# The last group of the second product by quarter products, and places of their own for three residuals

## The diff under test

Position 7 moves from `PLAIN` to `BY_QUARTERS`, so it uses the 112 matmuls of 256 columns with the sums on DVE and the rounding in place on ACT. The residuals of positions 5, 6 and 7 get places in room that positions 3 and 4 have left, so their loads wait for quarter products and not for stores; the order of transfers that SP issues is written out anew, with the last fetches and loads ahead of where they stood.

```diff
--- before.py
+++ after.py
@@ -112,9 +112,10 @@
 
 SECOND_UNCHECKED = 2
 ORDER = (LAST, 3, 0, 1, 2, 5, 6, 7)
-BY_QUARTERS = (2, 3, 4, 5, 6)
-PLAIN = (0, 1, 7)
+BY_QUARTERS = (2, 3, 4, 5, 6, 7)
+PLAIN = (0, 1)
 HALF_F = FT // 2
+FIRST_OWN = 5
 QUARTER_BANKS = ((0, 1, 2), (4, 5, 6))
 TAKEN = 5
 FIRST_BANK = (0, 1, 2, 3, 0, 1, 6, 4, 5, 2, 3, 0, 1, 6, 4, 5)
@@ -248,11 +249,12 @@
         last_tiles = FT - len(HELD)
         last_keep = part(0, last_tiles * GTOK).rearrange("p (f t) -> p f t", f=last_tiles)
 
-        xb_pair = [part(at, KT * GTOK).rearrange("p (k t) -> p k t", k=KT)
-                   for at in (last_tiles * GTOK, 0)]
+        slot_1, slot_2 = keep_at + keep_words, keep_at + 2 * keep_words
+        xb_at = ([last_tiles * GTOK, 0, last_tiles * GTOK, 0, last_tiles * GTOK]
+                 + [slot_1 + 2 * KT * GTOK, slot_1 + 3 * KT * GTOK, slot_2])
 
         def xb(n):
-            return xb_pair[n % 2]
+            return part(xb_at[n], KT * GTOK).rearrange("p (k t) -> p k t", k=KT)
 
         quarter_words = keep_words // QUARTERS
         assert KT * GTOK == quarter_words and last_tiles * GTOK == 3 * quarter_words
@@ -461,7 +463,8 @@
         y_acc = sem("y_acc")
         y_half = sem("y_half")
         y_ready = sem("y_ready")
-        xb_landed = [[sem(f"xb_landed{n}_{k}") for k in range(KT)] for n in range(2)]
+        xb_landed = [[sem(f"xb_landed{n}_{k}") for k in range(KT)]
+                     for n in range(2 + GROUPS - FIRST_OWN)]
         xb_begun = sem("xb_begun")
         xb_ready = sem("xb_ready")
         y_stored = [sem(f"y_stored{k}") for k in range(KT)]
@@ -471,6 +474,9 @@
         xTk_v = xT.rearrange("(k p) (g t) -> g k p t", p=P, t=GTOK)
         w1_v = w1.rearrange("(i a p) d -> i p a d", a=4, p=P)
         w2_v = w2.rearrange("(i p) f -> i p f", p=P)
+
+        def landed_of(n):
+            return xb_landed[n % 2 if n < FIRST_OWN else 2 + n - FIRST_OWN]
 
         def load_flag(engine):
             return engine.value_load(redo_flag[:, :], min_val=0, max_val=P)
@@ -572,6 +578,9 @@
                     nc.sync.dma_start(spill[s, :, n * piece:(n + 1) * piece],
                                       keep_flat[:, at:at + piece]).then_inc(spilled[n], 16)
 
+            def quarters_to(g):
+                return BY_QUARTERS.index(ORDER.index(g)) + 1
+
             def fetch(k):
                 s, n = k // QUARTERS, k % QUARTERS
                 if k < 2:
@@ -582,7 +591,7 @@
                     sp.wait_ge(own_ready, 2 * len(OWN))
                 else:
 
-                    sp.wait_ge(quarter_made, 7 if k < 2 + 2 * QUARTERS else 14)
+                    sp.wait_ge(quarter_made, 7 * quarters_to(0 if k < 2 + 2 * QUARTERS else 1))
                 sp.wait_ge(spilled[n], 16 * SPILL)
                 if s > 0:
                     sp.wait_ge(fetched[n], 16 * s)
@@ -596,10 +605,12 @@
 
             def load_again(n):
 
+                if n >= FIRST_OWN:
+                    sp.wait_ge(quarter_made, 7 * (quarters_to(1) if n < GROUPS - 1 else quarters_to(2)))
                 for d in range(KT):
-                    if n > 1:
+                    if 1 < n < FIRST_OWN:
                         sp.wait_ge(y_stored[d], (n - 1) * 16)
-                    nc.sync.dma_start(xb(n)[:, d], xTk_v[tokens(ORDER[n]), d]).then_inc(xb_landed[n % 2][d], 16)
+                    nc.sync.dma_start(xb(n)[:, d], xTk_v[tokens(ORDER[n]), d]).then_inc(landed_of(n)[d], 16)
 
 
             sp.wait_ge(acc_ready, GROUPS * PAIRS)
@@ -608,15 +619,32 @@
             sp.wait_ge(relu_ready, 1)
             sp.wait_ge(own_ready, 1)
             load_again(1)
-            fetches = {0: (2, 3), 1: (4, 5), 2: (6, 7), 3: (8,), 4: (9,), 5: (10, 11)}
             fetch(0)
             fetch(1)
-            for n in range(GROUPS):
-                store(n)
-                if n + 2 < GROUPS:
-                    load_again(n + 2)
-                for k in fetches.get(n, ()):
-                    fetch(k)
+            store(0)
+            load_again(2)
+            fetch(2)
+            fetch(3)
+            store(1)
+            load_again(3)
+            fetch(4)
+            fetch(5)
+            store(2)
+            load_again(4)
+            fetch(6)
+            fetch(7)
+            store(3)
+            load_again(5)
+            fetch(8)
+            fetch(9)
+            load_again(6)
+            store(4)
+            fetch(10)
+            fetch(11)
+            load_again(7)
+            store(5)
+            store(6)
+            store(7)
             for d in range(KT):
                 sp.wait_ge(y_stored[d], 16 * GROUPS)
 
@@ -657,7 +685,7 @@
             pool.wait_ge(scales2_ready, 1)
             for n in range(GROUPS):
                 for d in range(KT):
-                    pool.wait_ge(xb_landed[n % 2][d], n // 2 * 16 + 16)
+                    pool.wait_ge(landed_of(n)[d], n // 2 * 16 + 16 if n < FIRST_OWN else 16)
                     nc.gpsimd.tensor_scalar(xb(n)[:, d], xb(n)[:, d], bq2[:, d:d + 1], None,
                                             ALU.add).then_inc(xb_ready, 1)
 
@@ -1034,10 +1062,7 @@
                     for d in range(KT - 1):
                         if f == 0:
 
-                            if g == len(PLAIN) - 1:
-
-                                pe.wait_ge(y_ready, Y_RING + (BY_QUARTERS[-2] + 1) * KT)
-                            elif g > 0:
+                            if g > 0:
                                 pe.wait_ge(y_ready, Y_RING + PLAIN[g - 1] * KT + d + 1)
                         second_product(g, f, d)
                 pe.wait_ge(y_half, g + 1)
@@ -1438,8 +1463,6 @@
             whole_pairs(1, 2, PAIRS)
             for i in range(2, len(BY_QUARTERS)):
                 whole_pairs(i, 0, PAIRS)
-            for f in (2, 6, 10, 14):
-                ring_pair(2, f)
 
 
         @block.vector
@@ -1994,17 +2017,10 @@
                 take(i, 5, 1, 1, chain_at, quarter_taken)
                 if more:
                     sum_1(i + 1)
-                else:
-                    ring_pair(2, OWN[0])
                 take(i, 6, 0, 1, other_at, y_ready)
                 if more:
                     sum_2(i + 1)
-                else:
-                    ring_pair(2, OWN[1])
                 take(i, 7, 1, 0, chain_at, y_ready)
-            ring_pair(2, OWN[2])
-            ring_pair(2, OWN[3])
-            output(2, range(KT), last=True)
 
 
 def kernel(**inputs):
```

## The program it belongs to

```python
h = jax.nn.relu(quant_linear(x, w1, b1))        # 512 -> 2048
return quant_linear(h, w2, b2)                  # 2048 -> 512
...
xq, s_in = quant_act_uint8(x)                   # one scale for the whole tensor
wq, s_w = quant_weight_int8_perchannel(w)
bq = quant_bias_int32(b, s_in, s_w)
return jnp.einsum('btd,fd->btf', xq, wq) + bq
...
x = x + _L0_ffn_ref(_L0_cond_ref(x, cond_1024, ...), ...)
```

## The kernel as it stood

| | before |
|---|---|
| median of 3 runs | 477.6 us (477.08 to 477.7) |
| the profiled execution's own time | 477.68 us |
| its span | 475.9 us |
| TensorE busy | 466.0 us, 98% of the span |
| DVE busy | 328.8 us, 69% |
| ACT busy | 251.1 us, 53% |
| POOL busy | 98.6 us, 21% |
| matmuls of line 1072 (quarter products) | x560 matmuls of 256 columns |
| matmuls of line 1019 (plain products) | x192 matmuls of 512 columns |

### Its profile

How to read it: one execution, slowest core, us unless ns; L and a number is a source line. 1 busy time by engine, 2 the same in 40 slices (tenths; PEclk the granted TensorE clock), 3 DMA queues, 4 the chain that set the end, 5 groups by cost and what they waited for, 6 DMA issues and landing times.

```text
span 475.9 us, 8959 instructions
## 1 busy us (share of the span) xinstructions
PE 466.0 (98%) x3239; PEld 348.5 (73%) x3239; DVE 328.8 (69%) x545; ACT 251.1 (53%) x467; POOL 98.6 (21%) x69
## 2 busy tenths in 40 slices
PE   8999999999999999999979999999999999999997
PEld 3588888888999999999956444444444447888863
DVE  2789965467444454554587899988778886888862
ACT  0326454554333332332379888888884966991010
POOL 2833381210000000000000000000000674556650
PEclk9999999999999999999999999999999999999999
DMA  8983522110348100000000067740001588897784
GB/s 288 387 303 130 218 96 90 45 44 1 64 101 167 21 1 0 0 0 0 1 1 1 4 276 320 288 178 0 0 0 46 178 307 324 320 326 264 256 276 181
DMA packets 38174, 65.50 MB, mean 138 GB/s; under 512 B 19056, under 2 KB 19200, under 8 KB 34560
## 3 DMA queue, kind: packets, MB, share of 16 engines
q1 hardware_dynamic: 37472, 64.04, 39.2%
q10 hardware_dynamic: 576, 1.05, 0.7%
q0 software_dynamic: 96, 0.01, 0.0%
HBM read 39.93 MB, written 20.97 MB: 128 GB/s over the span
## 4 chain that ended last, share of the span: by engine, by line
PE 94%; DVE 3%; ACT 2%; DMA 1%; issue 1%; DVEq 0%; ACTq 0%
PE bank L888 21%; PE bank L685 18%; PE bank L1072 13%; PE bank L722 12%; PE bank L728 12%; PE bank L1019 8%; PE bank L712 4%; PE bank L770 3%; PE bank L748 1%; DMA arena<-x_t 1%; ACT arena L1260 1%; DVE slot_max L1635 1%; DVE arena L1629 1%; ACT arena L1266 0%; DVE arena L1887 0%
## 5 line engine op out<-in xcount | busy, mean ns | idle before, releaser
L661 POOL TENSOR_SCALAR arena<-arena,bq 128x512 f32<-128x512 f32 x32 | 57.8, 1818 | 307.1 <-DVEq L1969 275.2
L888 PE MATMUL bank<-arena,w_words 128*128 128x512 f16 (+1 forms) x512 | 112.3, 379 | 0.0
L1266 ACT ACTIVATE arena<-bank,bq,s_bits 128x512 f32<-128x512 f32 (+1 forms) x126 | 90.1, 766 | 21.2 <-PE bank L888 15.5
L888 PEld LDWEIGHTS bank<-arena,w_words 128*128 128x128 f16 x512 | 49.6, 98 | 57.9
L1847 DVE TENSOR_REDUCE hid_parts<-arena 128x1 f32<-128x1024 f32 x60 | 70.7, 1217 | 12.6 <-ACT arena L1266 12.3
L722 PE MATMUL bank<-arena 128*128 x512 | 63.5, 277 | 0.0
L728 PE MATMUL bank<-arena 128*128 x512 | 62.4, 275 | 0.0
L722 PEld LDWEIGHTS bank<-arena 128*128 128x128 f32 x512 | 59.7, 192 | 0.6 <-issue 0.4
L728 PEld LDWEIGHTS bank<-arena 128*128 128x128 f32 x512 | 59.7, 192 | 0.0
L685 PE MATMUL bank<-arena,w_words 128*128 128x256 f32 x224 | 53.3, 382 | 0.0
L1584 DVE TENSOR_TENSOR bank<-bank,arena 128x128 f32<-128x128 f32 x80 | 24.0, 300 | 35.7 <-PE bank L728 26.9
(11 more groups left out here) (118 smaller groups left out, 476.4 us busy)
## 6 DMA issues: line engine op xcount, KB each, us to landing
spill<-arena SPq DMA_DIRECT2D x12, 1024.0 KB, 3.9
arena<-spill SPq DMA_DIRECT2D x12, 1024.0 KB, 7.7
arena<-w SPq DMA_DIRECT2D x8, 1024.0 KB, 5.2
arena<-x_t SPq DMA_DIRECT2D x32, 256.0 KB, 3.6
y_t<-arena SPq DMA_DIRECT2D x32, 256.0 KB, 6.0
arena<-x_t SPq DMA_DIRECT2D x7, 1024.0 KB, 9.6
arena<-wx SPq DMA_DIRECT2D x4, 256.0 KB, 5.1
arena<-x_t ACTq DMA_DIRECT2D x4, 256.0 KB, 5.8
```

Source lines behind the costliest of these rows:

```text
L661: nc.gpsimd.tensor_scalar(xb(n)[:, d], xb(n)[:, d], bq2[:, d:d + 1], None, ALU.add).then_inc(xb_ready, 1)
L888: return nc.tensor.matmul(bank[:, at, :], w1t[:, k, f * P:(f + 1) * P], states_in[:, k, :], start=(k == 0), stop=(k == KT - 1))
L1266: return nc.scalar.activation(out[:, cols], bank[:, at, cols], ACT.Identity, bias=bq1[:, f:f + 1], scale=s1_bits[:, f:f + 1])
```

## Expected

TensorE was taken to bound the kernel: its last group ends 1.75 us earlier, the read-outs about 1.65 us earlier, and the stores follow as before, so span near 474.2 and time 476.0 us, range 475.1 to 477.1.

## Measured

The kernel needs nearly the same time, 0.27% less.

| | before | after |
|---|---|---|
| median, 9 runs each | 477.21 us (476.76 to 479.0) | 476.13 us (475.58 to 477.37) |
| the profiled execution: time, span | 477.68 us, 475.9 us | 477.37 us, 475.6 us |
| start of TensorE's second product in it | 369.60 us | 370.63 us |
| from there to the end of the span | 106.3 us | 104.97 us |

The ratio is 0.9973, with a 95% interval of 0.9963 to 0.9982: 1.29 us less (0.0027 x 477.21), and 0.9 to 1.8 us by the interval. The change in the medians is 1.08 us. The profiled execution of the changed kernel was the slowest of its nine. It came 1.03 us later to the second product than the profiled execution of before, in a part that the change doesn't touch, so its span hides the gain. Hence the last row of the table, which is used from here on as "the stretch": the span less the start of the second product. It is 1.33 us shorter.

A forecast was written before the change was run, and what follows sets the result against it.

The forecast's parts named there:

- TensorE's last group: End of the second product: by quarters it should take 12.23 instead of 13.98 us, ending at 470.63, 1.75 us earlier.
- The tail: Behind TensorE: two read-outs of 0.88 us together, ending near 471.6, about 1.65 us earlier; the stores follow as before.
- The last fetch: Transfers before the last group: issued near 437, landed by 451, rounding ended near 453.5, some 4 us to spare.
- 9.4 MB from 421 us on: Transfers: two stores, two loads, four fetches and a rest must pass, at 312 GB/s 30 us, until 451.
- the residuals come earlier than before: Transfers: a bare statement about the residual loads, with no size or deadline given.
- The forecast's danger: Transfers at 275 GB/s or less, worse order: last fetch at 458 or later, TensorE waits over 3 us, 479 us; slower: 0.07.

## Looking back

### Why the prediction was right

The forecast was 476.0 us, with a range of 475.1 to 477.1, and a gain of over 0.2% with a chance of 0.82. The kernel took 476.13 us, against 477.21 before, a gain of 0.27% whose interval (0.18 to 0.37%) reaches just below 0.2%. That the time itself lies within 0.13 us of the forecast is partly luck: the forecast set out from 477.6 us for the kernel before and took 1.6 us off, and both were a little too high.

The main cause of the gain is TensorE's last group: 64 matmuls of 512 columns took 13.98 us, and 112 matmuls of 256 columns take 12.23 us in a row of groups and 12.40 us as the last group, where the end of the last matmul counts and not the start of the next group. The forecast took 1.75 us as the difference of 13.98 and 12.23. That sets a last group with its end against a group inside a row; like against like it is 1.58 us, as measured from TensorE's start of the second product to its last matmul (102.78 us before, 101.20 after). This term was over-sized by 0.17 us. The Trainium skill, "TensorE: Matmul & The Clock Gate", section "Back-to-back issue gap", gives a gap of N / 2.4 + 2.5 ns for isolated matmuls of N columns at full clock; an estimate by it is 64 x 215.8 ns less 112 x 109.2 ns, or 1.59 us, and the trace agrees (217.4 and 109.2 ns a matmul). The same section gives about 131 ns for 512 columns in a stream of weight loads and matmuls, which is what this kernel has, and there the trace does not agree.

That the quarter products and not the transfers bring the gain was tested: with the last group put back to plain products, and the new order and places of the transfers left, the kernel took 477.77 us, a ratio of 1.0006 to the kernel before (0.9995 to 1.0017). And it is no matter of the last place in the order. With the second group of the order (position 1) by quarters too, the part from the start of the second product to the end fell from 104.97 to 103.33 us, 1.64 us for one group, although the time fell by 1.0 us only.

The tail, which is what comes behind the last matmul, was forecast to take 0.1 us of the 1.75 back in read-outs and nothing in stores, which left 1.65 us. Measured, the read-outs end 0.92 us behind TensorE and not 0.89, and the end of the span comes 2.85 us behind them and not 2.63. These 0.25 us taken back make 1.33 us of gain from TensorE's 1.58. The longer end goes with the quarter products: with the last group put back to plain products it was 2.65 us. Why is not shown. Before, the last four read-outs begin 0.66 us apart, and after, the last two take 0.88 us together, so the last stores leave closer to each other; that was not tested. So the forecast of 1.65 us was 0.3 us too high, 0.17 us of it at TensorE and the rest in the tail; the range of 475.1 to 477.1 was wide enough for both.

The transfers kept the times of the forecast, and this was in part luck. The last fetch was expected to be issued near 437 us and to land by 451; it was issued at 437.24 to 438.97, landed by 451.13, and the rounding ended at 453.32, 6 us before TensorE needed it. The forecast reckoned 9.4 MB from 421 us on, at 312 GB/s; 11.9 MB passed, at 394 GB/s. The rate was taken from a stage whose DMA share (the busy share of the DMA engines) was 0.88, and with a full queue it was 381 to 415 GB/s. The bytes were too few by nearly the same factor: the rest of the fetches before was nearer 2 MB than 1 (two fetches of 1 MB, issued at 418.5, landed at 426.9 and 429.4), the residual of position 7, issued at 439.02, went along with the last fetches, and the stores of position 5 began at 446.34. The two errors cancel.

One sentence of the forecast was true and yet left out what mattered: that the residuals come earlier than before. It didn't ask when they must come. In the changed kernel the one of position 6 has its bias in the first two tiles by about 445.5 us (an estimate: two of the four operations of POOL from 441.78 us, 7.49 us together), and its first read-out is at 449.15 us. With the quarter products kept, the two old places for the residuals, and the fetches issued as in the change, the kernel took 482.28 us, ratio 1.0115: the residual of position 6 came behind 2 MB of fetches, DVE could not read out the first product, TensorE stood for 2.43 us, and lost 1.66 us more to a clock at 0.50 behind it. With that residual ahead of the fetches it took 477.74 us (ratio 1.0013); in its profile the residual of position 7 came too late by 0.7 us. With old order and old places it took 488.38 us, as TensorE stood for 5.51 us for the rounding of the last fetches. So in the three orders tried the own places are a condition of the gain, although they save no time themselves: with them the residuals can leave before the stores of the group two places ahead, and the fetches still land in time. The forecast's danger, a last fetch too late, was rightly described and lay 6 us off; the nearer deadline was the residual's, with 3.6 us.

The best version that came out of this has position 1 by quarters as well, the last product in two banks and the last stores halved: 473.51 us, ratio 0.992 (0.9905 to 0.9935) to the kernel before.

### What to carry to other kernels

When a stage goes over to a scheme with less work on the limiting engine, list every operand of it with the time it must be there, not only the one that used to be late: here the last hidden values had 6 us to spare, and the residual that is added in at the first read-out was late by enough to stop TensorE for 2.43 or 0.70 us in the two old places. Compare a last group with a last group, or one in a row with one in a row: the two ways of counting differ by 0.17 us here. And where a kernel's first part scatters by 2.5 us, measure a change in the second part from a common mark in the profile: that stretch repeated to 0.02 us, and showed gains of 0.4 to 0.5 us that single medians could not settle.

### What the runs showed of the hardware

- TensorE's clock after a wait. After 2.43 us of standing, the granted clock was 0.50 (1.2 of 2.4 GHz) from 454 to 456 us, and 64 matmuls took 8.81 instead of 7.15 us; after 5.51 us of standing, 32 matmuls took 6.33 instead of 3.66 us; after 0.70 us the clock stayed at 1.00. A missed deadline thus cost 1.5 to 1.7 times the wait itself in the first two cases, and the wait alone in the third. The fall need not come in the wait: with the 5.51 us it came while TensorE stood (1.00 from 462.0 to 463.0 us, 0.50 from 463.5 us, start again at 464.67), with the 2.43 us it came after TensorE had started again at 452.48 (1.00 from 452.5 to 453.0 us, 0.57 from 453.0 to 453.5).
- The end of a kernel behind its last read-out was 2.80 to 2.86 us where the last group goes by quarters with stores of 256 KB (six kernels), 2.32 to 2.36 us with stores of 128 KB (three kernels), and 2.63 to 2.65 us behind a plain last group. Half the bytes saved 0.5 us; if the data's part goes with the bytes, it was about 1 us of the 2.85, an estimate.
- Full queues moved 381 to 415 GB/s at a DMA share of 1.01 to 1.03 while TensorE was busy for 12.20 of 12.20 us at full clock, with 12.23 us a group as before, so traffic at that rate did not slow the matmuls.
- DVE's sums of 128x2048 f16 took 1.21 us as a rule, but up to 1.66 us in places where POOL was at work on the residuals (453.44 us in the kernel after). Other sums beside POOL took 1.22 us (444.70 and 446.62 us, where POOL is busy from 441.78 to 449.27); what makes the difference was not tested.
